# Six dense products moved behind the last edge chunk, pair order at a graph step's start, and a shifted order of bias additions, in a four-block graph network on one core

## The edit

The dense products but the last six are spread over the 160 chunks; the last six follow the last chunk's product, and the first four products with the edge matrix wait each for its own bank instead of all copies. In steps 1 to 3 the first group takes its first two sources for targets 2 and 3, then for 0 and 1, where it took the first source in the order 2, 3, 0, 1 and then the second. In the decoder GpSimd's bias addition of a round comes in the next round, ahead of that round's multiplication and after the normalisation of the tile before.

```diff
--- before.py
+++ after.py
@@ -74,6 +74,7 @@
 WENC_AT = {3: (0, 1), 4: (2,), 5: (3,)}
 BESIDE = {3: (0, 16), 5: (16, 20), 7: (20, 24)}
 SPREAD = 24
+KEPT = 6
 STAGED = 3
 GROUPS = [(0, 4), (4, 4), (8, 2)]
 HALVES = 2
@@ -120,7 +121,7 @@
 
 def issued(c):
 
-    return SPREAD + c * (DENSE - SPREAD) // CH
+    return SPREAD + c * (DENSE - KEPT - SPREAD) // CH
 
 
 def tiles_for(n):
@@ -563,11 +564,12 @@
                 add_bias(t)
             pool.wait_ge(rscale, 2)
             for k in range(KD):
+                if k:
+                    pool.wait_ge(ln_out, NT + k)
+                    pool.wait_ge(ld_X[k - 1], LANDED)
+                    add_bias(STAGED + k - 1)
                 pool.wait_ge(ld_raw2[k % 2], 16 * (k // 2 + 1))
                 pool.tensor_tensor(raw2[k % 2], raw2[k % 2], inv_row, ALU.mult).then_inc(rmul, 1)
-                if k < NT - STAGED:
-                    pool.wait_ge(ld_X[k], LANDED)
-                    add_bias(STAGED + k)
 
             def add_input(t):
                 pool.wait_ge(g0_out, t + 1)
@@ -1566,6 +1568,8 @@
                 chunk_product(c % SLOTS, c)
                 for i in range(issued(c), issued(c + 1)):
                     dense_product(i)
+            for i in range(issued(CH), DENSE):
+                dense_product(i)
             pe.wait_ge(npass_set, 1)
             npass = pe.value_load(npass_i[0:1, 0:1], min_val=1, max_val=NWIN)
             with pe.If(npass > 1):
@@ -1585,11 +1589,12 @@
 
 
             pe.wait_ge(edges_done, 1)
-            pe.wait_ge(mm_out, LATER)
             for a in range(3 * MB):
                 m, i = divmod(a, 3)
                 c0, cn = NODES[i]
-                if a >= 4:
+                if a < 4:
+                    pe.wait_ge(mm_out, LATER - (1, 0, 3, 2)[a])
+                else:
                     pe.wait_ge(hout_set, a - 3)
                 for s in range(NT):
                     last = pe.matmul(bank(a % 4, cn), h2[:, s, m * TN:(m + 1) * TN], edges[:, s, c0:c0 + cn],
@@ -1696,8 +1701,11 @@
             def sum_order(k, g):
 
                 cnt = GROUPS[g][1]
-                first = [(0, (d + 2) % cnt) for d in range(cnt)] if g == 0 and k else [(0, d) for d in range(cnt)]
-                middle = [(s, d) for s in range(1, NT - LATE) for d in range(cnt)]
+                if g or k == 0:
+                    first = [(s, d) for s in range(2) for d in range(cnt)]
+                else:
+                    first = [(s, d) for pair in ((2, 3), (0, 1)) for s in range(2) for d in pair]
+                middle = [(s, d) for s in range(2, NT - LATE) for d in range(cnt)]
                 return first + middle + [(s, d) for d in range(cnt) for s in range(NT - LATE, NT)]
 
             def bank_free(k, t):
@@ -1729,7 +1737,7 @@
                     for i, (lhs, rhs_s) in enumerate(((m_hi, g_hi), (m_hi, g_lo), (m_lo, g_hi))):
                         last = pe.matmul(bank(t % ACCS), lhs[0:TN, slot, m], rhs_s[0:TN, s, :],
                                          start=(s == 0 and i == 0), stop=(s == NT - 1 and i == 2))
-                    if d == (1 if s == 0 and g == 0 and k else cnt - 1):
+                    if d == (1 if s < 2 and g == 0 and k else cnt - 1):
                         last.then_inc(slot_free, 1)
                     elif s == NT - 1:
                         last.then_inc(g_mm, 1)
```

## The computation

```python
x = x + L0_gnn(layernorm(x), edge_index, edge_weight)
x = x + L0_ffn(layernorm(x))
x = x + L1_gnn(layernorm(x), src, dst)
x = x + L1_ffn(layernorm(x))

# L0_gnn
h = sigmoid(x @ wenc.T + benc)
h2 = h @ conv_weight
agg = segment_sum(h2[src] * edge_weight[:, None], dst, num_segments=n)
hout = agg + h @ lin_weight.T
p = hout @ wdec.T + bdec

# L0_ffn: rows of x and columns of rhs are scaled to int8 by their largest value
acc = q_lhs @ q_rhs
p = acc * lhs_scale * rhs_scale

# L1_gnn
gnn = x1 = x @ W1 + b1
norm = dis[row] * dis[col]
for k in range(4):
    alpha = tanh(gnn[col] @ Wi[k] + gnn[row] @ Wj[k] + bg[k])
    gnn = gnn + segment_sum(norm * alpha * gnn[row], col)
```

## Baseline

| | us |
|---|---|
| median of 3 executions | 1131.35 (1129.72 to 1132.79) |
| the profiled execution | 1130.57 |
| its span | 1128.8 |
| TensorE matmuls busy in the span | 1098.1 (97%) |
| VectorE busy | 734.7 (65%) |
| ScalarE busy | 494.7 (44%) |
| GpSimd busy | 426.6 (38%) |

### One profiled run, no edit

The page is one execution under the profiler, slowest core; times in us unless marked ns, Lnnn a source line. Parts: engine busy times, 40 slices in busy tenths (PEclk is TensorE's granted clock), DMA queues, the critical chain, the costliest instruction groups (busy, mean ns, idle before and its releaser), DMA issues.

```text
span 1128.8 us, 14903 instructions
## 1 busy us (share of the span) xinstructions
PE 1098.1 (97%) x4996; PEld 816.3 (72%) x4996; DVE 734.7 (65%) x1438; ACT 494.7 (44%) x867; POOL 426.6 (38%) x394
## 2 busy tenths in 40 slices
PE   5999999999998999999999999999999999999998
PEld 3666656555676655577778778777789987789976
DVE  6899999857589887766785875856432366432232
ACT  8644444422068501344553644537553433653310
POOL 2133333473166011155453453574333333333331
PEclk9999999999999999999999999999999999999999
DMA  9100100242043300010000000010122222222226
GB/s 244 55 1 1 36 28 11 73 131 55 22 134 121 103 1 1 18 56 1 1 19 1 1 1 1 1 38 19 41 79 79 71 68 75 75 75 75 75 75 201
DMA packets 32265, 61.09 MB, mean 54 GB/s; under 512 B 2667, under 2 KB 21450, under 8 KB 32195
## 3 DMA queue, kind: packets, MB, share of 16 engines
q1 hardware_dynamic: 32195, 60.18, 17.9%
HBM read 55.06 MB, written 5.12 MB: 53 GB/s over the span
## 4 chain that ended last, share of the span: by engine, by line
PE 86%; DVE 8%; ACT 3%; issue 2%; POOL 1%; DMA 0%; DVEq 0%; SPq 0%; ACTq 0%
PE ps L1730 21%; PE ps L1776 18%; PE ps L1795 10%; PE ps L1595 8%; PE ps L1649 6%; PE ps L1529 6%; PE ps L1541 3%; PE ps L1513 3%; PE ps L1640 3%; PE ps L1548 3%; PE ps L1502 2%; PE ps L1626 1%; PE ps L1515 1%; DVE arena_high L646 1%; DVE st L628 1%
## 5 line engine op out<-in xcount | busy, mean ns | idle before, releaser
L588 POOL TENSOR_TENSOR w_lo<-w_raw,w_hi 128x1024 fp32r<-128x1024 f32 x48 | 115.4, 2403 | 208.7 <-ACT w_hi L1324 206.6
L583 POOL TENSOR_TENSOR m_lo<-m_scratch,m_hi 125x500 fp32r<-125x500 f32 (+1 forms) x120 | 137.4, 1154 | 145.2 <-ACT m_hi L1334 145.2
L1730 PE MATMUL ps<-g_hi,m_hi 125*125 125x512 f32 x400 | 160.0, 400 | 2.2 <-DVE state L963 2.2
L1730 PE MATMUL ps<-g_lo,m_hi 125*125 125x512 f32 x400 | 158.2, 395 | 0.0
L1730 PE MATMUL ps<-g_hi,m_lo 125*125 125x512 f32 x400 | 157.8, 395 | 0.0
L1776 PE MATMUL ps<-w_hi,x_hi 128*125 128x512 f32 x320 | 126.6, 396 | 1.1 <-DVE x_lo L1076 1.1
L1776 PE MATMUL ps<-w_hi,x_lo 128*125 128x512 f32 x320 | 126.1, 394 | 0.0
L1776 PE MATMUL ps<-w_lo,x_hi 128*125 128x512 f32 x320 | 126.1, 394 | 0.0
L1334 ACT ACTIVATE m_hi<-m_scratch 125x500 fp32r<-125x500 f32 (+1 forms) x120 | 66.3, 552 | 122.4 <-PE ps L1730 69.2
L945 DVE TENSOR_TENSOR m_scratch<-ps,arena_low 125x500 f32<-125x500 f32 (+1 forms) x120 | 69.4, 584 | 67.8 <-ACT ps L1359 66.1
L1513 PE MATMUL ps<-win_hot,lo_hot 125*125 125x220 f32 x320 | 113.1, 435 | 0.1
(11 more groups left out here) (182 smaller groups left out, 2213.5 us busy)
## 6 DMA issues: line engine op xcount, KB each, us to landing
w_raw<-in_W_ffn SPq DMA_DIRECT2D x48, 512.0 KB, 3.4
arena_high<-in_x SPq DMA_DIRECT2D x10, 448.0 KB
arena_high<-in_rhs SPq DMA_DIRECT2D x8, 512.0 KB, 3.5
arena_low<-in_rhs SPq DMA_DIRECT2D x8, 512.0 KB, 4.0
arena_low<-in_x SPq DMA_DIRECT2D x7, 448.0 KB
out_x<-arena_low SPq DMA_DIRECT2D x1, 2240.0 KB
arena_low<-in_W SPq DMA_DIRECT2D x1, 2048.0 KB, 8.9
arena_high<-in_wenc_t SPq DMA_DIRECT2D x4, 500.0 KB, 9.4
```

The lines of the kernel that those rows point to most:

```text
L583: pool.tensor_tensor(m_lo[0:TN, p % RING, m], m_scratch[0:TN, p % RING, m], m_hi[0:TN, p % RING, m].bitcast(F32), ALU.subtract).then_inc(l ...
L588: pool.tensor_tensor(split_view(w_lo[b][:]), raw_view(w_raw[raw][:]), split_view(w_hi[b][:].bitcast(F32)), ALU.subtract).then_inc(w_lo_set, 1)
L1730: last = pe.matmul(bank(t % ACCS), lhs[0:TN, slot, m], rhs_s[0:TN, s, :], start=(s == 0 and i == 0), stop=(s == NT - 1 and i == 2))
```

## A guess before measuring

TensorE was taken to bound the three places touched, apart from short waits, but not the end of the edge chunks. Gains of 3.2 us there, 2.0 in the decoder and none from pair order gave 1126.2 us, range 1122.8 to 1129.0.

## Measured

The edit hardly moved the run time (-0.46%).

The changed kernel takes 1124.97 us (median of 12, 1123.0 to 1128.12) against 1130.74 us (median of 12) for the kernel before; the ratio is 0.9954 with a 95% interval of 0.9946 to 0.9963. The profiled span fell from 1128.8 to 1123.2 us, by 5.6 us.

What follows compares the result with a forecast made beforehand.

Steps and rivals of the forecast that it cites:

- 3.2 us at the end of the edge chunks: Last 16 chunks, 250-column products: 3.7 us of TensorE time lost to VectorE's pace and the last window; 3.2 expected back.
- 2.0 us in the decoder: TensorE's waits for the normalisation chain, 5.1 us in all: 2.0 us counted as coming back.
- nothing in the graph steps: Graph steps: the pair order brings nothing, as TensorE's three state waits lie at the start of the second group.
- the final wait of 2.2 us: End of the edge chunks: TensorE's wait for the last window, to be filled with six products of 0.42 us.
- A product-free chunk: Edge chunks: a chunk alone takes about 0.33 us; the spread costs about 5.5 such bare chunks earlier.
- the first normalisation: Decoder, first tile: 2.48 us beside a bias addition, 0.81 undisturbed; starting the addition behind it frees 1.7 us.
- The later long normalisations: Decoder: two, of 2.83 and 2.95 us, beside multiplications of `raw2`; moved only indirectly, they may stay or shift.
- the most that can come back: Decoder: TensorE waits 5.1 us in all for the normalisation chain, the upper limit of the gain there.
- no wait lies at the start of a step: Graph steps: TensorE's state waits are not at a step's start, so the pair order brings nothing.
- The waits of 2.2 us at the start of the second group: Graph steps: three TensorE waits for the state, 2.2 us together, at 588.93, 662.09 and 735.15 us.
- The way to a slower kernel: Multiplications meet three more normalisations, 2 us each; chunks gain 3 us or less, small step stalls: near 1135 us.

## Looking back

### Why the prediction was right, and where it missed

The forecast was 1126.2 us, 5.2 us less, made of 3.2 us at the end of the edge chunks, 2.0 us in the decoder and nothing in the graph steps. Measured were 1124.97 us (ratio 0.9954, interval 0.9946 to 0.9963); by the traces the parts are 3.5, 1.5 and 0.2 us, and some 0.4 us elsewhere. Of the 3.5 us, 0.2 us lie ahead of the chunks, which begin at 44.04 us instead of 44.26; the change does not touch what comes before. That the sum came out so close is in part luck: the decoder gave 0.5 us less than foreseen, and the graph steps and the rest of the span gave 0.6 us that were not foreseen.

**Main cause: the end of the edge chunks.** With the six products moved and the others spread, and nothing else changed but the waits for the banks, the product with the edge matrix started 3.7 us earlier, 3.3 of them counted from the first chunk's product. The forecast's reason was that VectorE, at 0.96 us per chunk, and not TensorE, at 0.75 us, sets the pace in the last 16 chunks, whose products have 250 columns, and that fewer chunks are left for this stretch when the 500-column products reach further. That is what happened: with the same six products moved behind the last chunk but the others left at one per chunk, the last window was added 174.70 us after the first chunk's product, as in the kernel before; with the others spread it was 171.08 us. Filling the final wait of 2.2 us is thus not enough by itself: it pays only because the spread moves the end of the chunks 3.6 us forward, and the six products then take the time of VectorE's last additions.

The term was sized a little low, and the sizes are those of the whole change. A product-free chunk cost 0.36 us, not 0.33: the first 250-column product came 161.26 us after the first chunk's product instead of 159.12, 2.14 us for six of them. But from there to the edge product it is 10.11 us instead of 15.69, 5.58 us less; together that is 3.44 us (3.3 by the chain, which counts the edge product 0.16 us later). TensorE's need for that stretch was ten times 0.75 and six times 0.42, 10.0 us, so nearly nothing is lost there any more; the forecast left 0.5 us.

**The decoder: right mechanism, smaller size.** The forecast took 1.7 us from the first normalisation, which had run beside a bias addition (2.48 us instead of 0.81), and 2.0 in all. The stretch became 1.5 us shorter, and 1.8 us with the bias additions moved alone. The 0.3 us that the forecast added to the first normalisation's 1.7 were given no reason of their own, and did not come. An earlier start does not shorten the stretch by itself: with only the six products moved, the decoder began 4.0 us earlier and took 65.09 us against 65.23. The later long normalisations stayed, as the forecast thought they might: 2.88, 1.33 and 2.71 us after, 2.83, 1.05 and 2.95 before, and one more of 1.15. Their cause was only argued then; it is shown by making each multiplication of `raw2` wait for its tile's normalisation: all ten then take 0.81 us, TensorE's wait falls from 3.3 to 0.3 us, and the stretch takes 60.11 us. That is 5.1 us less than before the change, as much as the forecast had named as the most that can come back. Two normalisations of the changed kernel on VectorE, and the multiplications on GpSimd next to them, show what decides:

```profile
329.22 0.81 DVE L648 TENSOR_SCALAR arena_high<-arena_low,mv,rstd 125x1024 f32<-125x1024 f32 x1
...
335.55 2.88 DVE L648 TENSOR_SCALAR arena_high<-arena_low,mv,rstd 125x1024 f32<-125x1024 f32 x1
```

```profile
329.34 2.96 POOL L572 TENSOR_TENSOR arena_low<-arena_low,arena_high 128x1024 f32<-128x1024 f32 x1 [0.48 <-DMA arena_low<-in_rhs]
...
335.46 2.41 POOL L572 TENSOR_TENSOR arena_low<-arena_low,arena_high 128x1024 f32<-128x1024 f32 x1 [0.80 <-DMA arena_low<-in_rhs]
```

At 329 us the normalisation starts 0.12 us ahead of the multiplication and takes 0.81 us, while the multiplication takes 2.96 instead of 2.41. At 335 us it starts 0.09 us behind it and ends 0.56 us after it. The Trainium skill states such a rule in "SBUF — State Buffer", section "Who interferes with whom": a VectorE instruction in a two-port mode and a GpSimd instruction exclude each other for a whole instruction, and the order of issue decides who waits. The trace agrees in the order; the loser here ended 0.56 us after the winner, less than its own 0.81. In which mode the normalisation ran, no run here shows.

**The graph steps: a small miss.** The forecast said that no wait lies at the start of a step. There were three short ones, 0.8 us together, seen at the weight load and not among the matmuls' waits; this is the first, from the timeline of the kernel before:

```profile
560.47 0.18 PEld L1730 LDWEIGHTS ps<-g_hi,m_hi 125*125 125x125 f32 x1 [0.28 <-DVE state L963]
```

Loading the weights waited 0.28 us for the state, and the matmul behind it came some 0.09 us late. In the pair order this wait is gone, and the steps take 297.17 us instead of 297.36. The pair order was not run by itself. The two kernels with only the six products or only the bias additions changed keep the old order and have no such gain (297.35 and 297.49 us), and the changed kernel with its multiplications delayed has it (297.18 us). The waits of 2.2 us at the start of the second group are unchanged, as forecast.

**The way to a slower kernel** that was named, three more normalisations that meet a multiplication, did not come: one more did, at 0.3 us, and one did at 0.2 us with only the six products moved. By the program the multiplication's start hangs on a load that is issued after the rounding two tiles earlier, so an earlier decoder should shift both alike: the first long one after the first tile's started 0.13 us behind its multiplication before the change and 0.09 us behind it after.

What stays open: with the six products alone the timed ratio was 0.9955, a gain of 5 us where the trace has 4.1. The interval (0.9940 to 0.9971) covers this, and the medians, 1126.29 us of six executions against 1130.18 us of 21, are 3.9 us apart. The surplus comes from two of the six, which took 1123.55 and 1124.43 us with a granted clock of 0.999 over the run; the other four took 1126.16 to 1126.72 us at 0.996 to 0.998. Where in the span the clock stayed up in those two was not traced.

### What to carry to other kernels

Where a second engine sets the pace only in a last, lighter stretch, look at how long that stretch is, not only at the wait that ends it: saved work must be spread ahead of it, so that fewer rounds are left, and then fills the tail. Place GpSimd's operations right behind a VectorE operation like this normalisation, not by when their data land; a start 0.1 us too early cost 2 us here. Look for a wait in the weight loads as well as in the matmuls before calling a boundary free.

### What the runs showed of the hardware

The granted TensorE clock fell in three places where TensorE had idled 2.20 us at most. In the kernel with only the bias additions moved it fell behind a single wait of 2.20 us (0.64, then 0.50), and the first 80 records of the edge product took 31.34 us. In the kernel before, the same wait of 2.20 us left it at 1.00, and these records took 29.65 us. In the kernel with the six products behind the last chunk and the others not spread it fell while TensorE idled 0.3 to 0.4 us in front of each of four of the last chunks, and six products of 250 columns took 4.9 us. In the kernel before it fell behind twenty products of one column, with TensorE busy on the records throughout (columns: busy time of TensorE, weight loads, VectorE, ScalarE, GpSimd, then granted clock, DMA share, GB/s):

```profile
252.00:256.00 4.00, 4.00 (x7) 1.70 (x6) 2.48 (x6) 2.89 (x4) 0.00 (x0) 0.59 0.02 4
```

The 160 edge products behind these took 56.41 us by the chain; in the one profile where the clock did not fall there, that of the six products without the spread, 54.71 us. Each such stretch cost about 1.7 us or more, as much as the decoder's whole gain, so a single profile may hide or feign a change of that size.
